# Second attention: head pairs in half rows of the array, maxima and scores in groups, three banks for maxima

## The chip, the cores and the metric

One Trainium2 chip, all 8 cores. Each core computes 256 of the 2048 tokens (half of one of four batch entries) and exchanges nothing with the others. The metric is the device time in microseconds of the slowest core. The engines are called PE (TensorE), DVE (VectorE), ACT (ScalarE), POOL (GpSimd) and SP (the queue that issues the DMAs).

## The reference

Four blocks follow one another on x (4 x 512 tokens x 512), each added to x:

```
x = x + xattn0(layernorm(x), ctx)          # softmax of q.k over 512 x 512, one head
x = x + ffn0(layernorm(x))                 # 512 -> 2048 -> 512, gelu, router weight
x = x + xattn1(layernorm(x), ctx, pos)     # 32 heads of 16, axial rope on q and k
x = x + ffn1(layernorm(x))                 # weights rounded to -1, 0, 1 times their mean
```

The change touches the third. For each of 32 heads of 16 dimensions: logits = q k / 4 over 512 keys, w = softmax(logits), output = w v, and then a product with Wout and a bias. The second block takes all tokens, since the capacity equals the 512 of the input.

## The kernel before

All work of an engine is issued in an order written out by hand; semaphores tie the engines together. The second attention is cut into 16 units: a unit u is four heads of one tile of 128 queries (two tiles, eight quads of heads). Queries and keys are kept as stacks of 64 rows for each head: the rounded value, its rest and copies, so that one product in the single-pass format gives nearly full precision, and two rows that hold the negated maximum of the query (its rounded value and rest) against rows of ones in the key stack. A pair of heads fills 128 rows. The key stacks `kst` hold two heads in 128 rows. The query stacks `qst` (a ring of 8 units) have 128 columns for each head with the other head's 64 rows zero (set once by a memset, line 985), so that a product over all 128 rows gives one head's result.

The events of a unit, with their lines:
- S: two transposes (L578) of the staged queries into a bank, copied by ACT into the two halves of the rows (L782, L783).
- M0 to M3: the scores of one head with queries in partitions and 512 keys in columns (L586), of which DVE takes the maximum, negated (L1021).
- R: POOL splits the four maxima (L1164, L1166), PE transposes them (L592), ACT copies the rows (L802), and SP sends two DMAs (L370) that put them into the query stack.
- QK0 to QK3: scores of 128 keys for four heads with keys in partitions (L608, two products of 256 columns), shifted by the maximum; ACT takes the exponential of the 512 columns (L809). Banks 0 and 1 are filled in turn.
- AV: products with the values and a column of ones (L619), four heads in four column groups, into bank 4 at columns of `u % 4`; ACT copies them (ots, L814).
- O: PE transposes them (L624) into bank 2, DVE takes the reciprocal of the sum (L1050) and multiplies (L1052).
- T: a block of the attention output is transposed (L637), ACT rounds it (ath, L820), DVE takes the rest (atl, L1056).
- OP: the product of such a block with Wout (L551 to L556 by L383).

The order of all engines around the change is the one list ATTENTION: START, then one step for each unit, then a tail. Each engine passes through the list and issues what is its own of an event. A step u of before holds the maxima of unit u + 3, the scores of unit u, AV of u - 1 and O of u - 2, and small pieces of other work (FILL_MID, FILL: the rounding of the last weights TW on DVE, the OP parts, the layer norm of the last block):

```python
order = m[0] + [("QK", u, 0)] + m[1] + [("QK", u, 1)] + m[2] + [("O", u - 2, 0), ("QK", u, 2)] + FILL_MID.get(u, [])
order += [("AV", u - 1, 0)]
order += m[3][:1] + [("T", i, k) for i in range(T) for k in range(KF) if u == QUADS * i + 2 * k + 3]
order += m[3][1:] + [("QK", u, 3)] + FILL.get(u, [])
```

The banks of the 8-bank accumulator are assigned by psum_plan: for each use, its bank and how many uses stand before it. wait_bank waits until the earlier uses of the bank are read, group until this use is filled, wait_read until this use is read.

Of the kernel before, what the change touches and what calls it, by code (L numbers as in the profile page):

```python
# [22 lines left out]
P = 128  # L23
# [27 lines left out]
SCORE_BANKS = 2  # L51
# [14 lines left out]
def maxima_chunk(u):  # L66

    return [[("M", u, 0)], [("M", u, 1)], [("S", u + 1, 0), ("M", u, 2)], [("M", u, 3), ("R", u - 1, 0)]]


def attention_step(u):


    m = maxima_chunk(u + LEAD)
    order = m[0] + [("QK", u, 0)] + m[1] + [("QK", u, 1)] + m[2] + [("O", u - 2, 0), ("QK", u, 2)] + FILL_MID.get(u, [])
    order += [("AV", u - 1, 0)]
    order += m[3][:1] + [("T", i, k) for i in range(T) for k in range(KF) if u == QUADS * i + 2 * k + 3]
    order += m[3][1:] + [("QK", u, 3)] + FILL.get(u, [])
    if u + LEAD >= UNITS:
        order = [("QK", u, 0), ("QK", u, 1), ("O", u - 2, 0)] + FILL_MID.get(u, []) + [("AV", u - 1, 0)] + m[3][1:]  # L80
        order += [("T", i, k) for i in range(T) for k in range(KF) if u == QUADS * i + 2 * k + 3]
        order += [("QK", u, 2), ("QK", u, 3)] + FILL.get(u, [])
    return [e for e in order if e[0] in FILL_KINDS or 0 <= e[1] < UNITS]
# [9 lines left out]
START = [("LV", 2, 1), ("S", 0, 0), ("KC", 6, 0), ("M", 0, 0), ("S", 1, 0), ("KC", 7, 0), ("TA", 0, 0), ("M", 0, 1), ("LN", 2, 1),  # L93
         ("M", 0, 2), ("M", 0, 3)]
START += [("M", 1, 0), ("M", 1, 1), ("X3T", 1, 0), ("S", 2, 0), ("TA", 0, 1), ("M", 1, 2), ("R", 0, 0), ("TA", 0, 2), ("M", 1, 3),
          ("QP", 1, 0), ("X3R", 1, 0)]
START += [("M", 2, 0), ("S", 3, 0), ("TA", 0, 3), ("QP", 1, 1), ("M", 2, 1), ("M", 2, 2), ("R", 1, 0), ("M", 2, 3), ("QP", 1, 2),
# [4 lines left out]
ATTENTION = START + STEPS  # L102


def psum_plan():

    order = [("QKP", 0, 0), ("QKP", 1, 1)]
    order += [("KP", 0, 6), ("KP", 1, 7)]
    order += [("E", i, 2 + i) for i in range(CT)]
    order += [("KP", 2, 0), ("KP", 3, 1)]  # L110
    order += [("XT", i, 6 + i) for i in range(T)]
    order += [("AT", k, 2 + k) for k in range(CT)]
    order += [("XM", 0, 0), ("XM", 1, 1)]
# [5 lines left out]
    start = iter((2, 0, 6, 7) * LEAD)  # L119
    maxima = 0  # L120
    for kind, u, n in ATTENTION:
        if kind == "M":
            order.append((kind, (u, n), next(start) if u < LEAD else 6 + maxima % 2))
            maxima += 1
        elif kind in ("S", "R"):
            order.append((kind, u, 5))
        elif kind in ("O", "TS"):
            order.append((kind, u, 2))
        elif kind == "T":
            order.append((kind, (u, n), 2))  # L130
# [16 lines left out]
def build(nc, t):  # L147
    with ExitStack() as ctx:
# [6 lines left out]
        def overlay(name, words, *lives):  # L155

            out = {}
            for n, life in enumerate(lives):
                with ExitStack() as stack:
# [65 lines left out]
                    [("wt", [P, WT_RING, 4 * P], F32), ("qstpad", [P, 2 * CH], F32), ("qst", [P, RING, 2, 2, P], F32R)])  # L225
# [54 lines left out]
        nm_hi, nm_lo, qst_zero = sem("nm_hi"), sem("nm_lo"), sem("qst_zero")  # L280
# [45 lines left out]

        def three(ah, al, bh, bl):
            return ((ah, bh), (ah, bl), (al, bh))
# [5 lines left out]
        def _(sp):  # L334
# [31 lines left out]
            for u in range(UNITS):  # L366
                wait_read(sp, "R", u)
                for h in range(2):
                    r = 64 * h + ROW_MAX
                    sp.dma_start(f32(qst[r:r + 2, u % RING, :, h, :]), mrow[2 * h:2 * h + 2, u % 2]).then_inc(row_dma[u % 2], 16)  # L370
# [9 lines left out]
        def _(pe):  # L380
# [191 lines left out]
            def event(kind, u, n):  # L572
# [8 lines left out]
                elif kind == "M":  # L581
# [4 lines left out]
                    pe.matmul(wait_bank(pe, "M", (u, n)), qst[:, u % RING, n // 2, n % 2, :], kst[:, 2 * q + n // 2, :],  # L586
# [7 lines left out]
                elif kind == "QK":  # L594
                    number = CT * u + n
                    if n == 0:
                        pe.wait_ge(row_dma[u % 2], 32 * (u // 2 + 1))
                    if number < SCORE_BANKS:

                        for m in START:  # L600
                            if m[0] == "M" and PLAN["M", m[1:]][0] == number:
                                wait_read(pe, "M", m[1:])
                            elif m[0] == "X3T" and PLAN["X3T", m[1]][0] == number:
                                wait_read(pe, "X3T", m[1])
                    else:
                        pe.wait_ge(exp_done, number - SCORE_BANKS + 1)
                    for pr in range(2):
                        mm = pe.matmul(bank[number % SCORE_BANKS][:, pr * 2 * P:(pr + 1) * 2 * P], kst[:, 2 * q + pr, cols(n)],  # L608
                                       qst[:, u % RING, pr].rearrange("p h n -> p (h n)"), start=True, stop=True)
                    mm.then_inc(scores_ready, 1)  # L610
                elif kind == "AV":
                    if u == 0:
                        pe.wait_ge(av_zero, 1)
                    else:
                        pe.wait_ge(ot_done, u)
                    pe.wait_ge(exp_done, CT * (u + 1))
                    for k in range(CT):
                        for h in range(4):
                            mm = pe.matmul(bank[4][32 * h:32 * h + HD + 1, cols(u % 4)], va[:, k, 4 * q + h, :],  # L619
                                           wt[:, (CT * u + k) % WT_RING, cols(h)], start=(k == 0), stop=(k == CT - 1))  # L620
                    mm.then_inc(av_done, 1)
                elif kind == "O":
                    pe.wait_ge(ot_done, u + 1)
                    pe.transpose(wait_bank(pe, "O", u)[:, 0:P], ots[:, u % 2, :], ident).then_inc(filled("O", u), 1)  # L624
                elif kind == "TS":
                    pe.wait_ge(t_abs, KF)
                    pe.wait_ge(const_set, 1)
                    pe.matmul(wait_bank(pe, "TS", 0)[:, 0:KF], ones[:], scl[:, 0:KF], start=True, stop=True).then_inc(filled("TS", 0), 1)

            def tile_event(kind, i, k):  # L630
# [7 lines left out]
                elif kind == "OP":  # L638
                    output_part(i, k)
                elif kind == "HOT":  # L640
                    wait_read(pe, "R", UNITS - 1)
                    for _ in range(KEEP_UP):
                        pe.matmul(bank[PLAN["R", UNITS - 1][0]], kst[:, 0, 0:P], kst[:, 0, :], start=True, stop=True)
# [11 lines left out]
            pe.wait_ge(qst_zero, 1)  # L655
# [11 lines left out]
        def _(act):  # L667
# [112 lines left out]
            def stacks(u):  # L780
                src = group(act, "S", u)[:, 0:2 * P].rearrange("p (a n) -> p a n", a=2)
                act.activation(qst[0:64, u % RING, :, 0, :], src[0:64], ACT.Copy)  # L782
                act.activation(qst[64:P, u % RING, :, 1, :], src[64:P], ACT.Copy).then_inc(emptied("S", u), 1)  # L783

            for kind, u, n in ATTENTION:
                if kind == "S":
                    if u == 0:
                        act.wait_ge(qst_zero, 1)
# [15 lines left out]
                elif kind == "QK":  # L804
                    number = CT * u + n
# [3 lines left out]
                    act.activation(wt[:, number % WT_RING, :], bank[number % SCORE_BANKS], ACT.Exp, scale=float(HD) ** -0.5).then_inc(exp_done, 1)  # L809
                elif kind == "AV":  # L810
# [3 lines left out]
                    act.activation(ots[:, u % 2, :], bank[4][:, cols(u % 4)], ACT.Copy).then_inc(ot_done, 1)  # L814
# [11 lines left out]
        def _(dve):  # L826
# [158 lines left out]
            dve.memset(f32(qst[:].rearrange("p r a h n -> p (r a h n)")), 0.0).then_inc(qst_zero, 1)  # L985
# [33 lines left out]
            for kind, u, n in ATTENTION:  # L1019
# [27 lines left out]
                elif kind == "O":  # L1047
                    i, q = unit(u)
                    src = group(dve, "O", u)[:, 0:P].rearrange("p (h r) -> p h r", h=4)
# [224 lines left out]
```

## Time and profile before

| what | value |
|---|---|
| median of 3 runs | 202.59 us (201.87 to 202.95) |
| the profiled execution | 201.25 us, span of the slowest core (core 7) 199.4 us |
| PE busy | 176.3 us (88%) |
| DVE busy | 144.8 us (73%) |
| ACT busy | 116.1 us (58%) |
| POOL busy | 116.9 us (59%) |
| maxima L1021, DVE | x64, 42.2 us |
| exponentials L809, ACT | x64, 35.8 us |

The second attention starts with the first S at 111.28 us of the span and its last AV is at 185.87. Busy times are of one execution, on its slowest core. A busy PE is not a PE at its peak: products overlap, and their slots are read from the distance of their starts.

### The profile page before, as it was taken

What the parts mean: (1) busy time and instruction counts of PE and PEld (TensorE: products, weight loads), DVE (VectorE), ACT (ScalarE), POOL (GpSimd) and SP (SyncE); (2) the same over time, 40 slices, a digit from 0 to 9 for tenths busy, and PEclk for the clock granted to TensorE, in tenths of its full rate; (3) what the DMA queues carried; (4) which work ended last, traced back from release to release, by engine and by line L of the source; (5) the groups of instructions that cost most, each with busy time, mean ns of one, the idle gap of its engine ahead of it and who ended that gap; (6) DMA issues with size and microseconds to landing.
All of it is one profiled execution on the core that took longest, in us unless ns stands there. A gap on an engine that the chain in (4) does not pass through costs nothing.

```text
span 199.4 us, 3862 instructions; the slowest of 8 cores (195.3 to 199.4 us)
## 1 busy us (share of the span) xinstructions
PE 176.3 (88%) x1386; PEld 144.3 (72%) x1386; DVE 144.8 (73%) x240; ACT 116.1 (58%) x233; POOL 116.9 (59%) x183
## 2 busy tenths in 40 slices
PE   7799399999939954969999979999999999999784
PEld 6378298869927954859887757778878888768473
DVE  0888962779999999893241798689887898653263
ACT  3156384245983033543823688989887798778310
POOL 3242990199999999999043877656855740003030
PEclk9999757999975995899999999999999999999999
DMA  4999500198631140023005300000000000000002
GB/s 92 337 269 346 182 5 0 58 283 293 209 156 59 28 184 0 3 56 155 0 0 210 109 0 2 4 1 5 3 4 4 4 1 5 1 5 5 0 4 101
DMA packets 4210, 15.85 MB, mean 80 GB/s; under 512 B 480, under 2 KB 1248, under 8 KB 2784
## 3 DMA queue, kind: packets, MB, share of 16 engines
q1 hardware_dynamic: 4192, 15.62, 24.0%
q8 instruction: 11, 0.18, 0.4%
q14 instruction: 7, 0.06, 0.1%
HBM read 15.02 MB, written 0.52 MB: 78 GB/s over the span
## 4 chain that ended last, share of the span: by engine, by line
PE 57%; POOL 24%; DVE 6%; ACT 6%; issue 3%; DMA 2%; SPq 0%; ACTq 0%; POOLq 0%; DVEq 0%
PE banks L383 20%; PE banks L586 8%; PE banks L608 8%; PE banks L619 8%; POOL rbuf L1104 6%; POOL kstg L1122 4%; POOL kr L1112 4%; POOL kr L1109 3%; POOL x L1192 3%; DMA wqk<-in_wqk 2%; PE banks L433 2%; POOL kstg L1120 2%; POOL kstg L1119 2%; PE banks L442 2%; PE banks L501 1%
## 5 line engine op out<-in xcount | busy, mean ns | idle before, releaser
L1021 DVE TENSOR_REDUCE nmx<-banks 128x1 f32<-128x512 f32 x64 | 42.2, 687 | 9.5 <-PE banks L586 8.3
L809 ACT ACTIVATE wt<-banks 128x512 f32<-128x512 f32 x64 | 35.8, 588 | 3.9 <-PE banks L608 2.4
L608 PE MATMUL banks<-qst,kst 128*128 128x256 f32 x128 | 27.9, 306 | 0.5 <-ACT wt L809 0.5
L586 PE MATMUL banks<-kst,qst 128*128 128x512 f32 x64 | 28.0, 449 | 0.3 <-DVE nmx L1021 0.2
L608 PEld LDWEIGHTS banks<-qst,kst 128*128 128x128 f32 x128 | 20.3, 189 | 5.5 <-ACT wt L809 2.8
L1078 POOL TENSOR_TENSOR rstd<-veps,small_sb 128x1 f32<-128x1 f32 x8 | 4.4, 552 | 29.0 <-DVE veps L875 29.0
L383 PE MATMUL banks<-x2h,w1h 128*128 128x256 f32 x64 | 18.3, 286 | 0.1
L383 PE MATMUL banks<-x2l,w1h 128*128 128x256 f32 x64 | 18.1, 283 | 0.0
L383 PE MATMUL banks<-x2h,w1l 128*128 128x256 f32 x64 | 18.1, 283 | 0.0
L383 PE MATMUL banks<-w2h,gh 128*128 128x512 f32 x32 | 14.9, 465 | 3.1 <-ACT w2h L704 3.1
L619 PE MATMUL banks<-wt,va 128*17 128x128 f32 x512 | 17.1, 274 | 0.4 <-ACT wt L809 0.4
L738 ACT ACTIVATE g<-banks,small_sb 128x256 f32<-128x256 f32 x16 | 6.7, 472 | 16.4 <-PE banks L383 16.3
L1164 POOL TENSOR_SCALAR nms<-nmx 128x4 fp32r<-128x4 f32 x16 | 3.2, 198 | 22.1 <-DVE nmx L1021 22.1
L586 PEld LDWEIGHTS banks<-kst,qst 128*128 128x128 f32 x64 | 11.9, 187 | 4.8 <-issue 2.8
L749 ACT ACTIVATE kst<-banks 128x512 fp32r<-128x512 f32 x16 | 8.7, 598 | 10.6 <-PE banks L501 10.6
L619 PEld LDWEIGHTS banks<-wt,va 128*17 128x17 f32 x512 | 12.6, 97 | 2.7 <-issue 1.1
L383 PE MATMUL banks<-w2l,gh 128*128 128x512 f32 x32 | 14.2, 444 | 0.0
L383 PE MATMUL banks<-w2h,gl 128*128 128x512 f32 x32 | 14.0, 437 | 0.0
L936 DVE TENSOR_TENSOR w2l<-w2r,w2h 128x2048 fp32r<-128x2048 f32 x4 | 12.8, 3227 | 0.0
L1122 POOL TENSOR_TENSOR kstg<-kr,kstg 128x256 fp32r<-128x256 f32 x8 | 12.4, 1552 | 0.7
L383 PEld LDWEIGHTS banks<-x2h,w1h 128*128 128x128 f32 x64 | 12.2, 191 | 0.5 <-issue 0.5
L1119 POOL TENSOR_SCALAR kstg<-kr 128x256 fp32r<-128x256 f32 x8 | 8.1, 1011 | 7.7 <-PE banks L501 7.7
(182 smaller groups left out, 472.4 us busy)
## 6 DMA issues: line engine op xcount, KB each, us to landing
w1r<-in_w SPq DMA_DIRECT2D x4, 1024.0 KB, 12.9
w2r<-in_w SPq DMA_DIRECT2D x4, 1024.0 KB, 8.6
wkv<-in_wkv SPq DMA_DIRECT2D x2, 512.0 KB, 7.5
w1r<-in_l_wq SPq DMA_DIRECT2D x1, 1024.0 KB, 5.9
w2r<-in_l_wout SPq DMA_DIRECT2D x1, 1024.0 KB, 5.9
w2r<-in_l_wt SPq DMA_DIRECT2D x1, 1024.0 KB, 6.0
ct<-in_ctx SPq DMA_DIRECT2D x2, 256.0 KB, 4.6
x<-in_x SPq DMA_DIRECT2D x1, 512.0 KB, 6.8
```

Of the source, the lines that this page charges most:

```text
L383: mm = pe.matmul(dst, a_, b_, start=(first and n == 0), stop=(last and n == len(terms) - 1))
L586: pe.matmul(wait_bank(pe, "M", (u, n)), qst[:, u % RING, n // 2, n % 2, :], kst[:, 2 * q + n // 2, :], start=True, stop=True).then_inc(fil ...
L608: mm = pe.matmul(bank[number % SCORE_BANKS][:, pr * 2 * P:(pr + 1) * 2 * P], kst[:, 2 * q + pr, cols(n)], qst[:, u % RING, pr].rearrange(" ...
L619: mm = pe.matmul(bank[4][32 * h:32 * h + HD + 1, cols(u % 4)], va[:, k, 4 * q + h, :], wt[:, (CT * u + k) % WT_RING, cols(h)], start=(k == ...
L749: act.activation(kst[:, n, :], group(act, "KT", n), ACT.Copy).then_inc(emptied("KT", n), 1)
L809: act.activation(wt[:, number % WT_RING, :], bank[number % SCORE_BANKS], ACT.Exp, scale=float(HD) ** -0.5).then_inc(exp_done, 1)
L936: dve.tensor_tensor(w2l[c % SLOTS][:], w2r[c % SLOTS][:], f32(w2h[c % SLOTS][:]), ALU.subtract).then_inc(w2_los, 1)
L1021: dve.tensor_reduce(nmx[:, u, n:n + 1], group(dve, "M", (u, n)), AX.X, ALU.max, negate=True).then_inc(emptied("M", (u, n)), 1)
L1104: last = pool.tensor_tensor(r2[:, :, :, e], z2[:, :, :, 1 - e], sind[:, i, :, e].unsqueeze(1).to_broadcast([P, H, 2 * HALF]), ALU.mult)
L1112: pool.tensor_tensor(kr[:, i, :], kr[:, i, :], rbuf[:, 0, :], ALU.add).then_inc(k_rope, 1)
L1119: pool.tensor_scalar(sv[:, :, :, 1, :], src, 1.0, 0.0, ALU.mult, ALU.add)
L1122: pool.tensor_tensor(sv[:, :, :, 2, :], src, f32(sv[:, :, :, 0, :]), ALU.subtract).then_inc(kst_done, 1)
```

## The change

- Query stacks are plain: `qst` loses the axis of the head. ACT copies S in one instruction. The memset of the stacks on DVE and its semaphore go.
- A maxima product takes 64 of the 128 rows, the half of its head; M0 and M1 (M2 and M3) follow each other, into different banks. The maxima rotate over banks 5, 6, 7; S, R, T and TS use bank 2; O uses columns 256 to 383 of bank 4, whose first 256 columns AV uses in turn, and AV(u) gets a wait for the reading of O(u - 1).
- The scores of a unit are two groups (QK0, QK1) of 256 keys. A group has eight products of 128 columns over 64 rows; those of even heads go to bank 0, those of odd heads to bank 1. A group waits until both exponentials of the group before are done, and ACT starts after the whole group is there. AV reads the weights in the new order.
- A step is S, M0, M1, QK0, T, O, FILL_MID, AV, R, M2, M3, QK1, FILL; without maxima (the last three steps) it is QK0, O, FILL_MID, AV, R, T, QK1, FILL. T comes a step later than before where there are maxima, and ahead of O.

```diff
+    v = u + LEAD
+    t = [("T", i, k) for i in range(T) for k in range(KF) if u - (v < UNITS) == QUADS * i + 2 * k + 3]
+    if v < UNITS:
+        order = [("S", v + 1, 0), ("M", v, 0), ("M", v, 1), ("QK", u, 0)] + t + [("O", u - 2, 0)] + FILL_MID.get(u, [])
+        order += [("AV", u - 1, 0), ("R", v - 1, 0), ("M", v, 2), ("M", v, 3), ("QK", u, 1)] + FILL.get(u, [])
+    else:
+        order = [("QK", u, 0), ("O", u - 2, 0)] + FILL_MID.get(u, []) + [("AV", u - 1, 0), ("R", v - 1, 0)] + t
+        order += [("QK", u, 1)] + FILL.get(u, [])
...
+MAXIMA_BANKS = (5, 6, 7)
+SINGLE_BANK = {"S": 2, "R": 2, "T": 2, "TS": 2, "O": 4}
...
+        def half_rows(h):
+            return slice(64 * h, 64 * (h + 1))
...
-                    pe.matmul(wait_bank(pe, "M", (u, n)), qst[:, u % RING, n // 2, n % 2, :], kst[:, 2 * q + n // 2, :],
+                    rows = half_rows(n % 2)
+                    pe.matmul(wait_bank(pe, "M", (u, n)), qst[rows, u % RING, n // 2, :], kst[rows, 2 * q + n // 2, :],
...
+                        pe.wait_ge(exp_done, CT * u + PAIR * n)
+                    for k in range(PAIR):
+                        for pr in range(2):
+                            for h in range(2):
+                                rows = half_rows(h)
+                                mm = pe.matmul(bank[h][:, cols(2 * k + pr)], kst[rows, 2 * q + pr, cols(PAIR * n + k)],
+                                               qst[rows, u % RING, pr, :], start=True, stop=True)
...
                         pe.wait_ge(ot_done, u)
+                    if u >= 1:
+                        wait_read(pe, "O", u - 1)
                     pe.wait_ge(exp_done, CT * (u + 1))
...
-                act.activation(qst[0:64, u % RING, :, 0, :], src[0:64], ACT.Copy)
-                act.activation(qst[64:P, u % RING, :, 1, :], src[64:P], ACT.Copy).then_inc(emptied("S", u), 1)
+                act.activation(qst[:, u % RING], src, ACT.Copy).then_inc(emptied("S", u), 1)
...
-                    act.wait_ge(scores_ready, number + 1)
+                    act.wait_ge(scores_ready, CT * u + PAIR * (n + 1))
...
-            dve.memset(f32(qst[:].rearrange("p r a h n -> p (r a h n)")), 0.0).then_inc(qst_zero, 1)
```

## Rows read from the trace of the kernel before

**Rows 1.** Stages, 127.7 to 173.0: length, busy PE, PEld, DVE, ACT, POOL; clock; DMA

```profile
127.70:173.00 45.30, 45.11 (x560) 36.35 (x564) 37.89 (x83) 38.41 (x93) 23.81 (x67) 1.00 0.01 3
```

**Rows 2.** Chain of waits: start us, us, what; the AV of some units

```profile
127.70 1.00 PE banks L619 x32
...
139.70 1.00 PE banks L619 x32
...
144.11 1.00 PE banks L619 x32
...
173.02 1.00 PE banks L619 x32
```

**Rows 3.** Timeline, 147.4 to 156.5: start us, us, engine, line, operation

```profile
150.44 0.40 PE L586 MATMUL banks<-kst,qst 128*128 128x512 f32 x1
...
150.68 0.40 PE L608 MATMUL banks<-qst,kst 128*128 128x256 f32 x2
...
150.88 1.97 DVE L1021 TENSOR_REDUCE nmx<-banks 128x1 f32<-128x512 f32 x3 [0.67 <-PE banks L586]
...
152.39 1.07 PE L619 MATMUL banks<-wt,va 128*17 128x128 f32 x32
...
153.39 0.50 PE L586 MATMUL banks<-kst,qst 128*128 128x512 f32 x1
...
153.75 0.37 PE L592 MATMUL banks<-ident_r,nms 128*128 128x128 f32 x2
...
153.96 0.47 PE L608 MATMUL banks<-qst,kst 128*128 128x256 f32 x2
```

**Rows 4.** Groups by line and form, 130 to 175: count, busy us, mean ns, idle before

```profile
L1021 DVE TENSOR_REDUCE nmx<-banks 128x1 f32<-128x512 f32 x44 | 29.3, 687 | 6.8 <-PE banks L586 5.9
...
L820 ACT ACTIVATE ath<-banks 128x128 fp32r<-128x128 f32 x5 | 1.4, 278 | 1.1 <-PE banks L637 1.1
```

**Rows 5.** Timeline, 171 to 200

```profile
175.92 0.27 PE L624 MATMUL banks<-small_sb,ots 128*128 128x128 f32 x1
...
176.22 0.18 DVE L1050 RECIPROCAL rinv<-banks 128x4 f32<-128x4 f32 x1 [1.05 <-PE banks L624]
176.44 0.22 DVE L1052 TENSOR_TENSOR atok<-banks,rinv 128x64 f32<-128x64 f32 x1
...
178.73 0.89 PE L608 MATMUL banks<-qst,kst 128*128 128x256 f32 x4
...
179.24 1.08 ACT L809 ACTIVATE wt<-banks 128x512 f32<-128x512 f32 x2 [0.18 <-PE banks L608]
...
184.64 1.09 ACT L809 ACTIVATE wt<-banks 128x512 f32<-128x512 f32 x2
...
185.87 1.07 PE L619 MATMUL banks<-wt,va 128*17 128x128 f32 x32 [0.42 <-ACT wt L809]
```

**Rows 6.** Chain of waits: eight transposes of a key stack

```profile
100.80 0.63 PE banks L501 x8
```

**Rows 7.** Timeline, 81 to 88, and the tile of the staged keys (min/median/max ns)

```profile
81.21 6.65 POOL L1122 TENSOR_TENSOR kstg<-kr,kstg 128x256 fp32r<-128x256 f32 x1
81.66 3.47 DVE L985 MEMSET qst<- 128x4096 f32 x1 [0.80 <-issue]
...
84.20 1.93 ACT L704 ACTIVATE w2h<-w2r 128x2048 fp32r<-128x2048 f32 x1
...
87.91 0.87 PE L501 MATMUL banks<-ident_r,kstg 128*128 128x128 f32 x8 [1.56 <-POOL kstg L1122]
...
L1122 POOL TENSOR_TENSOR kstg<-kr,kstg x8: 732/738/6646, 76.3 to 105.8; 128x256 fp32r<-128x256 f32 x8
```

**Rows 8.** Timeline, 109 to 128: the first copy of the first S

```profile
111.71 0.38 ACT L782 ACTIVATE qst<-banks 64x256 fp32r<-64x256 f32 x1 [1.28 <-PE banks L578]
```

**Rows 9.** Stages of 2 us around two idle times of PE, columns as in rows 1

```profile
56.00:58.00 2.00, 0.00 (x0) 0.00 (x0) 2.00 (x1) 2.00 (x3) 1.92 (x2) 0.93 0.03 8
86.00:88.00 2.00, 0.44 (x3) 0.09 (x2) 2.00 (x2) 0.13 (x1) 2.00 (x2) 1.00 0.00 0
```

More of the change, by code:

```diff
@@ L50 @@
 STAGE_RING = 4
-SCORE_BANKS = 2
+PAIR = 2
 LEAD = 3
@@ L63 @@
 SM_ALL = SM_MHALF + 1
-def maxima_chunk(u):
-    return [[("M", u, 0)], [("M", u, 1)], [("S", u + 1, 0), ("M", u, 2)], [("M", u, 3), ("R", u - 1, 0)]]
 def attention_step(u):
[L74 to L82, printed above, removed]
+    v = u + LEAD
[6 more added lines that the diff above has]
+        order += [("QK", u, 1)] + FILL.get(u, [])
     return [e for e in order if e[0] in FILL_KINDS or 0 <= e[1] < UNITS]
@@ L118, in psum_plan @@
     order += [("X3T", 0, 0), ("QP", 0, 1), ("KT", 2 * QUADS - 2, 3), ("KT", 2 * QUADS - 1, 1)]
-    start = iter((2, 0, 6, 7) * LEAD)
     maxima = 0
@@ L122, in psum_plan @@
         if kind == "M":
-            order.append((kind, (u, n), next(start) if u < LEAD else 6 + maxima % 2))
+            order.append((kind, (u, n), MAXIMA_BANKS[maxima % 3]))
             maxima += 1
[L125 to L130, printed above, removed]
+        elif kind in SINGLE_BANK:
+            order.append((kind, (u, n) if kind == "T" else u, SINGLE_BANK[kind]))
         elif kind == "OP" and n == 0:
@@ L594, in event @@
                 elif kind == "QK":
-                    number = CT * u + n
                     if n == 0:
                         pe.wait_ge(row_dma[u % 2], 32 * (u // 2 + 1))
[L598 to L604, printed above, removed]
-                    else:
[L606 to L610, printed above, removed]
+                    if u == 0 and n == 0:
+                        wait_read(pe, "X3T", 1)
+                    else:
+                        pe.wait_ge(exp_done, CT * u + PAIR * n)
[5 more added lines that the diff above has]
+                                               qst[rows, u % RING, pr, :], start=True, stop=True)
+                                if k == PAIR - 1 and pr == 1:
+                                    mm.then_inc(scores_ready, 1)
                 elif kind == "AV":
@@ L618, in event @@
                         for h in range(4):
-                            mm = pe.matmul(bank[4][32 * h:32 * h + HD + 1, cols(u % 4)], va[:, k, 4 * q + h, :],
-                                           wt[:, (CT * u + k) % WT_RING, cols(h)], start=(k == 0), stop=(k == CT - 1))
+                            mm = pe.matmul(bank[4][32 * h:32 * h + HD + 1, cols(u % 2)], va[:, k, 4 * q + h, :],
+                                           wt[:, (CT * u + PAIR * (k // PAIR) + h % 2) % WT_RING, cols(2 * (k % PAIR) + h // 2)], start=(k == 0), stop=(k == CT - 1))
                     mm.then_inc(av_done, 1)
@@ L623, in event @@
                     pe.wait_ge(ot_done, u + 1)
-                    pe.transpose(wait_bank(pe, "O", u)[:, 0:P], ots[:, u % 2, :], ident).then_inc(filled("O", u), 1)
+                    pe.transpose(wait_bank(pe, "O", u)[:, cols(2)], ots[:, u % 2, :], ident).then_inc(filled("O", u), 1)
                 elif kind == "TS":
@@ L640, in tile_event @@
                 elif kind == "HOT":
-                    wait_read(pe, "R", UNITS - 1)
+                    wait_read(pe, "M", (UNITS - 1, 3))
                     for _ in range(KEEP_UP):
-                        pe.matmul(bank[PLAN["R", UNITS - 1][0]], kst[:, 0, 0:P], kst[:, 0, :], start=True, stop=True)
+                        pe.matmul(bank[PLAN["M", (UNITS - 1, 3)][0]], kst[:, 0, 0:P], kst[:, 0, :], start=True, stop=True)
                 elif kind == "X4T":
@@ L654, in _ @@
             second(3, 1, (1, 2, 3)).then_inc(filled("F2", 1), 1)
-            pe.wait_ge(qst_zero, 1)
             event("S", 0, 0)
@@ L804, in _ @@
                 elif kind == "QK":
-                    number = CT * u + n
-                    act.wait_ge(scores_ready, number + 1)
+                    act.wait_ge(scores_ready, CT * u + PAIR * (n + 1))
                     if u >= 2:
                         act.wait_ge(av_done, u - 1)
-                    act.activation(wt[:, number % WT_RING, :], bank[number % SCORE_BANKS], ACT.Exp, scale=float(HD) ** -0.5).then_inc(exp_done, 1)
+                    for h in range(2):
+                        act.activation(wt[:, (CT * u + PAIR * n + h) % WT_RING, :], bank[h], ACT.Exp,
+                                       scale=float(HD) ** -0.5).then_inc(exp_done, 1)
                 elif kind == "AV":
@@ L813, in _ @@
                         group(act, "O", u - 2)
-                    act.activation(ots[:, u % 2, :], bank[4][:, cols(u % 4)], ACT.Copy).then_inc(ot_done, 1)
+                    act.activation(ots[:, u % 2, :], bank[4][:, cols(u % 2)], ACT.Copy).then_inc(ot_done, 1)
                 elif kind == "X3T":
@@ L1048, in _ @@
                     i, q = unit(u)
-                    src = group(dve, "O", u)[:, 0:P].rearrange("p (h r) -> p h r", h=4)
+                    src = group(dve, "O", u)[:, cols(2)].rearrange("p (h r) -> p h r", h=4)
                     dve.reciprocal(rinv[:, u], src[:, :, HD]).then_inc(o_rinv, 1)
```

14 lines of the change are left out of this document (6 added, 8 removed).

## The prediction, made before the changed kernel ran

> **What bounds the kernel now.** I read the row of stages first: in the eleven full steps of the second attention the PE is busy 45.11 of 45.30 us at full clock, the DVE 37.89 and the ACT 38.41 [rows 1]. So PE sets the pace there, and the DVE is not far behind. The chain of waits gives the pace itself, from one start of the products with the values (AV) to the next [rows 2]: 127.70 to 139.70 is three steps of 4.00; 139.70 to 144.11 is one step of 4.41 that holds an output part (OP); all eleven, to AV(11) at 173.02, take 45.32; the four steps from there to AV(15) at 185.87 [rows 5] take 12.85. The timeline of one step shows how these are filled [rows 3]: a maxima product takes a slot of 0.24 (150.44 to 150.68), AV 1.00 (152.39 to 153.39), a pair of transposes 0.21 (153.75 to 153.96). In this kernel a transposed output (O) is never waited for by the PE until much later: its bank is not AV's.
>
> **What the change removes on PE.** Per step two slots of 0.24, if the two heads of a pair really run side by side in the two halves of the rows. The scores now are sixteen products of 128 columns instead of eight of 256. Side by side, a pair costs at least the 0.08 that a load and stream of 128 columns take in the key transposes (eight in 0.63) [rows 6]: a group (QK0 or QK1) is 4 x 0.08 = 0.32, 0.64 in all, where the eight old ones took 4 x 0.24 = 0.96. If the loads go one after the other it is 1.28. No row shows half rows at work; the ends are 0.46 (stream alone, as before, halved) and 1.28, and I take 0.64, the nearest shape. All of this would be worth 0.8 us a step if PE set the pace.
>
> **The wait that it adds.** O now lives in bank 4, the bank of AV, so AV(u-1) gets a wait for the reading of O(u-2). O(u-2) is issued only just ahead of AV in the same step. The DVE reads it, and in its order there stand before this reading the reductions of M0 and M1 of the step, and where there is a T its rest. Behind the waiting AV on PE stand R, M2, M3 and QK1. M2 and M3 are again what the DVE reduces next. So a ring closes through DVE and PE, with nothing overlapping:
> M2 starts to its reduction 0.44 (150.44 to 150.88) [rows 3]; four reductions, M2, M3, M0, M1, three in 1.97 [rows 3] and 0.687 each [rows 4], 4 x 0.67 = 2.70; reciprocal and multiply of O 0.44 (176.22 to 176.66) [rows 5]; the wake of AV 0.14 (exps end at 184.64 + 1.09 = 185.73, AV starts at 185.87) [rows 5]; AV 1.00; R 0.21; the change to half rows 0.12; then M2 again. Sum 5.05.
> Is O itself ready in time? QK1 starts 0.24 after M2; its exps start 0.52 later (three pair slots and a product of 0.28; the old two products took 0.51, 178.73 to 179.24), both take 1.09 [rows 5], wake 0.06: QK0 starts at 1.91 after M2, O at 1.91 + 0.42 + 0.12 = 2.45, readable 0.30 later (175.92 to 176.22) [rows 5], at 2.75. DVE is through its reductions only at 3.14, so the DVE ring decides. M0 and M1, between QK1 and QK0, are hidden in PE's wait for the exps; scores banks are no longer filled alternately, and ACT stands still for each group, but that is a ring of only 4.0 (rival D).
> The 0.12 is the gap in row 153.39 to 153.75, 0.36 with one 0.24 slot in it and a change from product to transpose [rows 3]; ends 0 and 0.21.
> The Trainium skill (TensorEngine Tiling (Array Packing), Key Properties) says that a change of tiling mode drains the engine; the new order has six such changes a step where the old had two. In the ring above only one of them counts, so rule and row (0.12) part by some 0.1 a step.
> After a step with an OP (u = 5, 7, 9, 11), M0 comes at 0.24 + 0.32 + 0.12 + 0.72 (three slots of 512 columns) + 0.21 + 0.12 = 1.73, its reduction at 2.17 instead of 1.79: 5.43.
> **Steps with a T** (u = 4, 6, 8, 10, 12). T stands before O now, and its first copy (ath) stands on ACT behind both exps of QK0; the rest of T on DVE waits for it and O's reading stands behind that. From QK0: 0.62 (0.52 and an open load) + 1.09 exps + 0.28 ath [rows 4] + 0.03 + 0.28 rest of T (taken as long as ath) + 0.44 + 0.14 = 2.88 to AV. AV is at 1.91 + 2.88 = 4.79 after M2, and 1.00 + 0.21 + 0.12 later comes the next M2: 6.12.
> Steps 2 to 12: 2 x 5.05 + 5 x 6.12 + 4 x 5.43 = 62.4, against 45.3 [rows 2]: +17.1.
>
> **The last four steps** have no maxima, so only O's round trip and the exps count. AV(12): 1.33 (AV, R, change) + 1.91 + 1.42 (QK0 0.42, change 0.12, O 0.30, 0.44, 0.14) = 4.66. AV(13): behind AV(12) ACT has three copies (ots, row maxima, ath) ahead of QK1's exps: QK0 to QK0 4.70. AV(14): 1.42 + 1.00 + 0.12 + 0.52 + 1.09 + 0.06 = 4.21. AV(15) waits for both last exps: 3.0. Sum 16.6 against 12.85: +3.7.
>
> **The memset of the stacks** is gone. It holds DVE for 3.47 us from 81.66, and the GpSimd subtraction begun at 81.21 takes 6.65 [rows 7], through it and through the DVE subtraction behind it; its median over the eight is 0.738, and PE stood 1.56 us waiting for it at 87.91 [rows 7]. Without it the DVE subtraction (between the memset's end at 85.13 and the GpSimd's at 87.86, so under 2.7 us) starts at 81.7, DVE then waits for ACT's rounding till 84.20 + 1.93 = 86.13 [rows 7], and GpSimd is through by about 85, before PE asks at 87.91 - 1.56 = 86.35. From 87.91 to the first S transposes at 111.28 PE works with one gap of 0.2, so all 1.56 comes forward. Ends: 0 and 2. The Trainium skill (SBUF — State Buffer, Who interferes with whom) says that a DVE instruction with two SBUF inputs blocks a GpSimd one that reads; the trace agrees in that the 6.65 outlasts the memset.
>
> **The start.** S's two copies of 0.38 on ACT (the first at 111.71) become one [rows 8]; three such pairs lie on the chain between 111.3 and 123.3: -1.1 (ends 0 and -1.5). Their other savings, the maxima by pairs and three banks for four, are off it: there the DVE reduces one after another.
> R comes right behind AV, and the row DMAs on SP follow R's copy; their reader is QK0 two steps later, over 8 us off, so they cost nothing; nor does the longer contiguous row they write. GpSimd's split of the maxima is over some 3 us after M2, R at 4.7.
>
> **Sum.** +17.1 + 3.7 - 1.56 - 1.1 = +18.1. The profiled execution took 201.25, so 219.4; it lies 1.3 below the median 202.59, and I put the median after at 220.
>
> **Rivals.**
> A. Half rows load one after the other (0.64 a group). In plain steps QK0 slides to 2.24 and O is readable at 3.4: +0.3; T steps +0.6; last steps +0.4: +2 +3 +1.6, about 227. For it: loads and products were in one stream always; against: AV's 32 products of four heads pass in 1.00, 0.03 each. By the Trainium skill (TensorE: Matmul & The Clock Gate, Packing small matmuls) loads of other rows overlap products in flight, and the sum stays as forecast.
> B. DVE is free when O comes, since M0 and M1 reach it sooner than reckoned. Then O's own round trip closes a ring through PE and ACT: QK0 0.42, change 0.12, O to AV 0.30 + 0.44 + 0.14 = 0.88, AV 1.00, R 0.21, change 0.12, M2 with M3 0.24, QK1 to exps 0.52, exps 1.09, wake 0.06 = 4.66, some 5.3 with a T: eleven steps 54.5, last four +2.5: 54.5 - 45.3 + 2.5 - 2.7 = +9, 210. Against it: 2.70 of reductions have to fit between M2 and O at 2.45.
> C. The clock falls. PE stands still for up to 2.2 us between O and AV in T steps and 1.1 in others. After 3 us of idleness (PE 0.00 busy in 56 to 58) the clock fell, but not after the 1.56 (86 to 88, PE busy 0.44 of 2.00, clock 1.00) [rows 9]. At 1.2 GHz AV, R and M2 cost about 1.2 more in the ring: +13 to +20, 233 to 240.
> D. The other side: the wait on O's reading holds nothing up, and PE gets from O to AV in 0.24 as it would without it. The ring of B is then 4.66 - 0.64 = 4.02 against 4.12 on average now: -1 over the steps, last steps +1.5, with the two savings 199 to 200.5. It decides while AV comes no more than about 0.2 us later than that (0.1 from the steps, 2.66 less 1.5 over fifteen steps another 0.08); the forecast has it 1.0 later in plain steps. For it: the old order let O be read at leisure, and rows of DVE show it 16% idle. Against it: the DVE's reciprocal and multiply alone are 0.44, and the count that AV waits for is that of the O just issued.
> That the half rows don't run side by side at all for the maxima changes little: M3's reduction waits for M2's anyway.
>
> **Chances.** The forecast (215 to 224) 0.60; A 0.12; B 0.14; C 0.06; D 0.08. D is split: faster by over 0.5% 0.05 (about what a measurement tells from no change), within 0.5% 0.03; so slower 0.92. Range 209 to 229, which leaves out C, D and the ends of A.
>
> **What would show it.** Right: in the waits, PE (AV or its loads) waiting for the DVE's multiply of O, some 1.1 us in plain and 2.1 in T steps; the DVE waiting for the M2 product; the AV starts 5.0 to 6.2 apart, alternating; PE busy near 60% in these stages; the GpSimd subtraction at 81 shortened to under 4 us and the S transposes some 1.5 earlier. Wrong: AV starts about 4 apart with no such wait (D), half-row loads at twice the slots (A), a clock of 0.5 in the stage (C).

## The result, and the profile after

The changed kernel takes 254.9 us (median of 5, 251.43 to 259.13) against 202.59: the ratio is 1.2477, 95% interval 1.2391 to 1.2564. The direction was forecast, the size was not: 220 was predicted, and 254.9 lies beyond the range's end of 229. (Some medians, that of the changed kernel among them, contain slower executions with some cores at a lower clock; the ratios leave these out, so 1.2477 is not 254.9 by 202.59.)

From the page after: the span, and the clock granted in 40 slices of it.

```profile
span 251.6 us, 4072 instructions; the slowest of 8 cores (248.6 to 251.6 us)
...
PEclk9798799987986999997855555559755555557869
```

Three stages of the kernel after (length; busy PE, PEld, DVE, ACT, POOL; clock; DMA): first S to AV(0), AV(0) to AV(15), the end.

```profile
107.22:125.78 18.56, 15.90 (x93) 10.61 (x92) 14.34 (x24) 11.18 (x28) 13.57 (x44) 0.87 0.10 30
125.78:235.47 109.69, 91.61 (x853) 67.55 (x851) 44.33 (x102) 46.69 (x106) 24.92 (x71) 0.57 0.01 2
235.47:251.60 16.13, 11.90 (x82) 9.78 (x82) 5.33 (x13) 1.15 (x3) 1.84 (x2) 0.79 0.10 33
```

The same stages of the kernel before, which stood at full clock in all three:

```profile
111.25:127.63 16.38, 14.34 (x85) 10.79 (x84) 14.36 (x25) 14.14 (x35) 13.60 (x44) 1.00 0.09 33
127.63:185.87 58.24, 56.86 (x733) 45.53 (x732) 44.10 (x102) 48.64 (x117) 26.12 (x71) 1.00 0.01 3
185.87:199.40 13.53, 9.31 (x82) 7.38 (x82) 5.39 (x14) 1.15 (x3) 1.81 (x2) 1.00 0.11 39
```

Of the 52.2 us that the span grew, 51.5 are in the middle stage, 2.2 in the start, 2.6 in the end; what lies ahead is 4.0 shorter. Of that, 2.5 was gained before the place of the memset, where the two kernels do the same: the first staged key is at 68.8 instead of 71.3. It is not part of the change. The granted clock of the middle stage, 1.00 before, is 0.57: mostly the level of 1.2 GHz. That is what the prediction named as the sign of its rival C. The DVE and the ACT work about as long as before in it and are idle the rest.

The chain of waits after, with the AV of units 2 to 7 (start us, us), which answers to [rows 2]:

```profile
140.64 1.91 PE banks L616 x32
...
148.93 1.91 PE banks L616 x32
...
157.02 1.91 PE banks L616 x32
...
165.32 1.91 PE banks L616 x32
...
172.20 1.07 PE banks L616 x32
...
178.42 1.49 PE banks L616 x32
```

One AV takes 1.91 at the lower level and 1.07 at the higher. Steps with a T or an output part ahead are 8.1 to 8.3 apart at the lower level, a step with neither 7.2 (133.42 to 140.64). Of the eleven full steps only 172.20 to 178.42, where the clock had come back, is at full clock: 6.22, with a T. The timeline ahead of 165.32, answering to [rows 5]:

```profile
163.45 0.42 PE L621 MATMUL banks<-small_sb,ots 128*128 128x128 f32 x1
...
164.26 0.28 ACT L814 ACTIVATE ath<-banks 128x128 fp32r<-128x128 f32 x1
164.57 0.29 DVE L1049 TENSOR_TENSOR atl<-banks,ath 128x128 fp32r<-128x128 f32 x1 [1.27 <-ACT ath L814]
164.78 0.17 DVE L1043 RECIPROCAL rinv<-banks 128x4 f32<-128x4 f32 x1
164.99 0.23 DVE L1045 TENSOR_TENSOR atok<-banks,rinv 128x64 f32<-128x64 f32 x1
...
165.32 1.91 PE L616 MATMUL banks<-wt,va 128*17 128x128 f32 x32 [1.45 <-issue]
```

This is the wait as predicted for a step with a T: AV starts 0.10 after the DVE's multiply of O, which stands behind T's rest, which stands behind ACT's ath, which stands behind two exponentials. PE idled 1.45. (The row says "issue": the releaser isn't inferred; the multiply ends at 165.22.)

### The profile page after: what moved, and what is told of

Its sections match the earlier page's. It is cut to its first block, busy times and chain, and to the rows that moved or that the text cites. A ratio compares the mean times of both kernels' runs of the same rounds, so it can differ in the third digit from the quotient of the medians.

```text
span 251.6 us, 4072 instructions; the slowest of 8 cores (248.6 to 251.6 us)
## 1 busy us (share of the span) xinstructions
PE 211.0 (84%) x1514; PEld 165.3 (66%) x1514; DVE 138.0 (55%) x239; ACT 110.9 (44%) x217; POOL 111.0 (44%) x183
## 4 chain that ended last, share of the span: by engine, by line
PE 72%; issue 11%; DVE 7%; ACT 7%; DMA 2%; POOL 0%; SPq 0%; DVEq 0%; ACTq 0%; POOLq 0%
PE banks L379 32%; PE banks L616 11%; PE banks L602 10%; PE banks L583 5%; ACT wt L802 4%; PE banks L589 2%; PE banks L497 2%; PE banks L621 2%; DMA wqk<-in_wqk 2%; PE banks L429 2%; DVE xn L877 2%; DVE nmx L1014 1%; PE banks L438 1%; PE banks L634 1%; DVE nmax L894 1%
## 5 line engine op out<-in xcount | busy, mean ns | idle before, releaser
L1014 DVE TENSOR_REDUCE nmx<-banks 128x1 f32<-128x512 f32 x64 | 41.0, 686 | 46.1 <-PE banks L583 46.1
L802 ACT ACTIVATE wt<-banks 128x512 f32<-128x512 f32 x64 | 34.8, 595 | 30.2 <-PE banks L602 30.2
L616 PE MATMUL banks<-wt,va 128*17 128x128 f32 x512 | 27.6, 384 | 14.3 <-issue 13.3
L602 PEld LDWEIGHTS banks<-qst,kst 64*128 64x128 f32 x256 | 29.5, 294 | 10.4 <-issue 8.1
L616 PEld LDWEIGHTS banks<-wt,va 128*17 128x17 f32 x512 | 19.6, 130 | 19.9 <-issue 18.4
L602 PE MATMUL banks<-qst,kst 64*128 64x128 f32 x256 | 29.6, 372 | 3.5 <-ACT wt L802 2.8
L583 PE MATMUL banks<-kst,qst 64*128 64x512 f32 x64 | 23.6, 689 | 0.9 <-DVE nmx L1014 0.8
L808 ACT ACTIVATE ots<-banks 128x128 f32<-128x128 f32 x16 | 4.4, 277 | 30.2 <-PE banks L616 30.2
L583 PEld LDWEIGHTS banks<-kst,qst 64*128 64x128 f32 x64 | 9.0, 250 | 5.7 <-issue 1.5
L379 PEld LDWEIGHTS banks<-x2l,w1h 128*128 128x128 f32 x64 | 12.3, 192 | 0.0
```

Of the source, the lines that this page charges most:

```text
L379: mm = pe.matmul(dst, a_, b_, start=(first and n == 0), stop=(last and n == len(terms) - 1))
L583: pe.matmul(wait_bank(pe, "M", (u, n)), qst[rows, u % RING, n // 2, :], kst[rows, 2 * q + n // 2, :], start=True, stop=True).then_inc(fill ...
L602: mm = pe.matmul(bank[h][:, cols(2 * k + pr)], kst[rows, 2 * q + pr, cols(PAIR * n + k)], qst[rows, u % RING, pr, :], start=True, stop=True)
L616: mm = pe.matmul(bank[4][32 * h:32 * h + HD + 1, cols(u % 2)], va[:, k, 4 * q + h, :], wt[:, (CT * u + PAIR * (k // PAIR) + h % 2) % WT_RI ...
L802: act.activation(wt[:, (CT * u + PAIR * n + h) % WT_RING, :], bank[h], ACT.Exp, scale=float(HD) ** -0.5).then_inc(exp_done, 1)
L1014: dve.tensor_reduce(nmx[:, u, n:n + 1], group(dve, "M", (u, n)), AX.X, ALU.max, negate=True).then_inc(emptied("M", (u, n)), 1)
```

## The experiments

The measure for all is the stage from AV(0) to AV(15) of the profiled execution's slowest core; it was 58.2 us before and 109.7 after. A step is the time from one AV to the next.

**Half rows, no wait.** Against the kernel after:

```diff
-MAXIMA_BANKS = (5, 6, 7)
-SINGLE_BANK = {"S": 2, "R": 2, "T": 2, "TS": 2, "O": 4}
+MAXIMA_BANKS = (6, 7)
+SINGLE_BANK = {"S": 2, "R": 2, "T": 2, "TS": 2, "O": 5}
...
-                    if u >= 1:
-                        wait_read(pe, "O", u - 1)
```

> The changed kernel with O in bank 5 of its own, the maxima in banks 6 and 7, and no wait of AV for the reading of O; half rows stay. Two theories of why PE has the clock of 1.2 GHz in the second attention. I: PE stands idle in the ring O, DVE, AV. Then without the wait the clock stays at 1.0 granted, AV starts are 4.1 to 4.4 us apart, and the time is 200 to 206 us. H: products on half the rows don't keep the clock up. Then it stays at 0.5, only the 0.6 to 1.4 us of waiting leave each step of 8.1, and the time is 235 to 245.

Measured: 224.9 us (219.4 to 232.9), stage 74.9. Its row:

```profile
129.28:204.19 74.91, 68.39 (x853) 50.32 (x852) 46.03 (x102) 46.38 (x106) 25.94 (x71) 0.85 0.01 3
```

The clock came between the two theories: 1.00 in the middle steps, 0.50 and 0.81 in the first two, 0.56 to 0.73 in three of the last four. Without the waits half rows do not bring the clock down to what it is in the changed kernel. At full clock the steps are 4.44 and 4.78 in turn, longer than the 3.94 and 4.41 before.

**Full rows, with the wait.** The kernel after with padded stacks again, products over 128 rows:

```diff
-                    rows = half_rows(n % 2)
-                    pe.matmul(wait_bank(pe, "M", (u, n)), qst[rows, u % RING, n // 2, :], kst[rows, 2 * q + n // 2, :],
+                    pe.matmul(wait_bank(pe, "M", (u, n)), qst[:, u % RING, n // 2, n % 2, :], kst[:, 2 * q + n // 2, :],
...
-                            for h in range(2):
-                                rows = half_rows(h)
-                                mm = pe.matmul(bank[h][:, cols(2 * k + pr)], kst[rows, 2 * q + pr, cols(PAIR * n + k)],
-                                               qst[rows, u % RING, pr, :], start=True, stop=True)
+                            mm = pe.matmul(bank[k][:, pr * 2 * P:(pr + 1) * 2 * P], kst[:, 2 * q + pr, cols(PAIR * n + k)],
+                                           qst[:, u % RING, pr].rearrange("p h n -> p (h n)"), start=True, stop=True)
```

> The changed kernel with full-row products: zero-padded query stacks as before (two copies of S; the memset behind the last subtraction of the DVE), maxima over 128 rows, the two scores groups as four products of 256 columns each; order, banks and AV's wait for O as in the changed kernel. I (idleness): the clock falls as in the changed kernel, 245 to 262 us. H (half rows): the clock stays at 1.0 and the ring of DVE and PE that the prediction sums decides: AV starts 5.1 to 6.3 apart, 219 to 228 us.

Measured: 232.5 us (ratio 1.1558, 1.151 to 1.1607), between the two again. Stage 90.6:

```profile
127.08:217.65 90.57, 67.84 (x736) 52.73 (x735) 44.80 (x102) 49.97 (x116) 24.67 (x71) 0.87 0.01 2
```

Order and waits are those of the kernel after, and yet the clock is 0.87 where that one's is 0.57. So the rows of the products matter beside idleness. (The busy shares, 75% here and 84% there, can't be set against each other: a product lasts nearly twice as long at the lower level.)

Idleness counts as well. With full rows only, the clock fell behind the waiting of three of the five steps with a T, in each of which PE is busy 4.1 of 6.4 us, and came back within the step that followed:

```profile
140.00:145.00 5.00, 2.70 (x29) 2.01 (x31) 3.32 (x8) 2.98 (x7) 2.70 (x9) 0.92 0.02 4
145.00:150.00 5.00, 5.00 (x44) 3.85 (x36) 1.99 (x4) 2.37 (x6) 1.15 (x6) 0.74 0.00 1
150.00:155.00 5.00, 3.59 (x49) 2.72 (x48) 3.72 (x8) 3.28 (x8) 1.91 (x5) 1.00 0.01 2
```

Its chain at full clock shows the ring that the prediction summed:

```profile
164.23 1.07 PE banks L612 x32
...
169.69 0.18 ACT ath L814
169.87 0.02 issue
169.89 0.29 DVE atl L1050
170.18 0.10 DVE rinv L1044
170.28 0.02 issue
170.30 0.24 DVE atok L1046
...
170.63 1.07 PE banks L612 x32
...
175.89 1.07 PE banks L612 x32
```

That is 6.40 with a T and 5.26 with an OP ahead. Of the two steps with neither, one is 5.04 (132.84 to 137.88) and the first of all is 5.76, both at full clock.

**Extra products that fill PE's waiting.** Against the kernel after (maxima in banks 6 and 7):

```diff
+                    with_t = u + 2 in (4, 6, 8, 10, 12)
+                    for _ in range(8 if with_t else 4):
+                        pe.matmul(bank[5], kst[:, 0, 0:P], kst[:, 0, :], start=True, stop=True)
...
+                    if u > 0 and n == 0:
+                        for _ in range(2):
+                            pe.matmul(bank[5], kst[:, 0, 0:P], kst[:, 0, :], start=True, stop=True)
```

> The changed kernel with extra products whose results nobody reads, over all rows and 512 columns, into bank 5 (the maxima in banks 6 and 7): four between O and AV, eight in steps with a T, two ahead of QK0. They fill PE's waiting. If the prediction's sum was right apart from the clock, the clock is 1.0 in the attention, AV starts are 5.1 to 6.4 apart, and the time is 219 to 226. If half rows hold the clock down whatever else PE does, it stays at 0.5 and the extra products make it over 255.

Measured: 238.4 us (ratio 1.1852, 1.1796 to 1.1908). The clock is as expected, so half rows do not hold it down whatever else PE does. The time is not as expected: the steps are 6.03 and 7.07 in turn, and PE is busy nearly throughout, so the extra products delay what they stand ahead of.

```profile
130.31:221.77 91.46, 87.73 (x960) 61.39 (x959) 44.88 (x102) 46.29 (x106) 24.64 (x71) 1.00 0.01 2
```

Even with that added work it is faster than the changed kernel (a ratio to before of 1.1852 against 1.2477, some 13 us): the clock is worth more than the work.

**The same extra products over 64 rows.**

```diff
-                        pe.matmul(bank[5], kst[:, 0, 0:P], kst[:, 0, :], start=True, stop=True)
+                        pe.matmul(bank[5], kst[0:64, 0, 0:P], kst[0:64, 0, :], start=True, stop=True)
```

> As the run with the extra products, which kept the clock at 1.0 (238.4 us), but the extra products take 64 rows instead of 128: the same columns, the same time on PE, half the array. Theory H' (half rows count for less than full ones in what keeps the clock): the clock falls again in the attention, below 0.8 over the kernel, 255 us or more. Rival I' (only that PE is busy counts): clock 0.94, 236 to 241 us.

Measured: 271.2 us (269.5 to 278.6); over the cores the clock of the profiled execution is 0.79 to 0.89, on the slowest core in the stage 0.65, and whole stretches of it stand at 0.50:

```profile
129.69:252.96 123.27, 120.42 (x961) 86.64 (x959) 45.45 (x103) 46.56 (x106) 25.00 (x72) 0.65 0.01 2
```

The number of products and columns is the same; only the rows differ. It is not the changes of tiling mode either: this run has seven a step, the run with full rows eight. The chain shows what the low clock looks like (start us, us; the AV of units 3, 9 and 10):

```profile
155.75 1.84 PE banks L619 x32
...
218.95 1.84 PE banks L619 x32
...
226.37 1.00 PE banks L619 x32
```

From 144 to 222 of the span this core stands at 0.50 while PE is busy all the time, and behind that at 1.00 with products of the same kinds; core 0 of the same execution is back at 1.00 from 159 on. So a busy PE is not enough, and rival I' falls. But the rows also say what half rows do and what they don't: they did not bring the clock down for good. In the two profiled executions the clock fell at 144 on this core, and at 197 to 218 on four others, where it fell on no core with full rows. And once low it stayed low for up to 78 us, where in the attention of all full-row runs here it was back within 14 us, mostly within 7.

**Both taken out.** Full rows, no wait, the rest of the changed order:

> The changed kernel with both taken out: full-row products and zero-padded stacks, O in bank 5 without AV's wait, maxima in banks 6 and 7. Theory: waiting and half rows each take something from PE's activity, and either one alone leaves the clock between (0.90 granted in both single runs). With both out the clock is 1.0 through the attention (0.94 to 0.96 over the kernel, as before); the rest is the order itself: AV starts 4.5 to 5.0 apart, 207 to 215 us. Rival: the clock dips come from the start of the attention alone (there the maxima now wait for banks), whatever the rows: dips stay, 218 to 230.

Measured: 214.6 us (ratio 1.0529, 1.0441 to 1.0617), stage 69.7:

```profile
127.54:197.25 69.71, 61.94 (x736) 46.61 (x735) 46.02 (x102) 49.84 (x116) 24.68 (x71) 0.98 0.01 3
```

The clock holds but for two of the last four steps. Steps are 4.64 and 4.83: this is the order's own price, 11.5 us over the stage (a small part of it the low clock of those two), which I put down to the scores in groups that PE and ACT take by turns (no run takes these out).

**O at the head of the step**, with the wait kept and three maxima banks:

```diff
-        order = [("S", v + 1, 0), ("M", v, 0), ("M", v, 1), ("QK", u, 0)] + t + [("O", u - 2, 0)] + FILL_MID.get(u, [])
+        order = [("S", v + 1, 0), ("O", u - 2, 0), ("M", v, 0), ("M", v, 1), ("QK", u, 0)] + t + FILL_MID.get(u, [])
```

> The changed kernel with the event O moved to the head of the step, ahead of M0 and M1 on all engines; AV's wait for its reading stays, half rows and three maxima banks too. Theory: the DVE reads O ahead of the two reductions and AV no longer waits; steps at full clock 4.0 to 4.6, but half rows still leave the clock unsteady as in the run without the wait: 205 to 225 us. Rival: the wait is not what held AV (the exponentials do): 245 or more.

> The changed kernel with full rows and with O at the head of the step: the wait is met early, three maxima banks. If rows and wait are the whole cause, what is left is the order with scores in groups, a ring of QK0, AV, QK1 and exponentials: clock 1.0 in the attention, AV starts 4.3 to 4.8 apart, 204 to 212 us. Rival: a further cost in the change that neither covers: over 215.

Measured with half rows: 224.0 us (220.9 to 237.3), stage 77.5 at a clock of 0.80, steps at full clock 4.33 and 4.64. With full rows: 212.5 us (ratio 1.0534, 1.0482 to 1.0586), just above the 204 to 212 expected; stage 72.3, middle steps 4.51 and 4.85. The two stages:

```profile
127.40:204.88 77.48, 69.11 (x852) 52.12 (x851) 46.64 (x103) 46.06 (x106) 26.13 (x72) 0.80 0.01 3
...
124.60:196.93 72.33, 60.70 (x736) 47.40 (x736) 46.29 (x102) 49.41 (x116) 26.04 (x71) 0.93 0.01 3
```

So the wait costs by where O stands, behind the two reductions and, in steps with a T, behind T's rest; moved ahead of them it is met before AV. In steps at full clock half rows are 0.2 shorter than full ones here, and 0.20 and 0.05 shorter in the two runs without the wait (4.44 and 4.78 against 4.64 and 4.83); that is all they give. The clock in the full-row run was not 1.0 throughout but 0.93: it dips in the last steps, where PE still waits.

**The wait alone, in the kernel before:**

```diff
                         pe.wait_ge(ot_done, u)
+                        wait_read(pe, "O", u - 1)
```

> The kernel before with one edit: AV(u-1) also waits for the DVE's reading of O(u-2), which stays in bank 2; order, rows and banks as before. O is issued 0.4 us ahead of AV, and the DVE has three reductions of the step before it. Theory of the prediction's ring, with full rows: AV starts 4.8 to 5.6 apart, +9 to +16 us, 210 to 218; PE idle up to 1 us a step, which full rows can bear: clock 0.93 or more over the kernel. Rival: idleness alone brings the clock down: under 0.90 and over 222.

Measured: ratio 1.0567 (1.0485 to 1.0649), profiled stage 70.3 against 58.2, steps 4.84 and 5.32 in turn:

```profile
127.93:198.24 70.31, 57.86 (x732) 45.95 (x732) 44.19 (x102) 48.99 (x117) 26.17 (x71) 1.00 0.01 3
```

PE is idle for 12.4 us of it, up to 0.84 at a time ahead of AV, and the clock stays at 1.00: among full rows these short waits did not bring it down. The longer ones of the steps with a T, in the run with full rows and the wait, did.

**Half rows alone, in the kernel before,** for the maxima only:

```diff
-                    pe.matmul(wait_bank(pe, "M", (u, n)), qst[:, u % RING, n // 2, n % 2, :], kst[:, 2 * q + n // 2, :],
+                    rows = slice(64 * (n % 2), 64 * (n % 2) + 64)
+                    pe.matmul(wait_bank(pe, "M", (u, n)), qst[rows, u % RING, n // 2, n % 2, :], kst[rows, 2 * q + n // 2, :],
```

> The kernel before with one edit: the maxima products take the 64 rows of their head (the other rows held zeros), in the old order, alone among full-row products. Nothing waits more. It adds up to eight changes of tiling mode a step and takes rows from the array. Mode changes alone, at 0.05 to 0.12 each: +5 to +11 us at full clock, 206 to 213. If half rows also pull the clock down: clock under 0.90 and over 215. If neither costs: 200 to 203.

Measured: 233.7 us (226.4 to 237.1); the cores of one execution differ, 212.5 to 224.6, with their clocks, also within one die. The cores of the first die:

```profile
core 0: 212.6 us, clock 0.952
core 1: 212.5 us, clock 0.944
core 2: 223.6 us, clock 0.901
core 3: 224.6 us, clock 0.886
```

```profile
125.00:135.00 10.00, 10.00 (x25) 5.93 (x24) 4.32 (x7) 4.65 (x10) 4.22 (x15) 0.50 0.00 1
135.00:145.00 10.00, 10.00 (x56) 6.43 (x56) 4.05 (x10) 4.51 (x10) 3.49 (x10) 0.50 0.01 2
145.00:155.00 10.00, 10.00 (x95) 6.34 (x94) 5.92 (x13) 6.43 (x17) 3.06 (x10) 0.86 0.01 2
155.00:165.00 10.00, 10.00 (x102) 6.60 (x101) 7.05 (x16) 7.19 (x17) 4.69 (x14) 1.00 0.01 2
```

(The four lines are core 3's stages in the attention, with columns as above.) PE is busy 10.00 of 10.00 us in each, at 0.50 until about 148 and at 1.00 from there to the end of the attention. Here too the fall is shared and the return is not: on core 0 the clock fell as well (0.83 in 115 to 125) but was back after some 3 us. From there on its timeline is at full clock and gives the price of a change of tiling mode, that is of the row count for which the array is set:

```profile
152.34 0.50 PE L587 MATMUL banks<-kst,qst 64*128 64x512 f32 x1
152.77 0.50 PE L609 MATMUL banks<-qst,kst 128*128 128x256 f32 x2
153.20 0.49 PE L587 MATMUL banks<-kst,qst 64*128 64x512 f32 x1
```

Slots of 0.43 where [rows 3] have 0.24: 0.19 for a change between these neighbours, where the prediction took 0.12. Steps grew from 3.94 and 4.41 to 4.87 and 5.48; by the two orders a step has seven more changes, so 0.13 to 0.15 each on average. Both halves of the expectation came true, the time of changes alone on cores such as core 0 (212.6), the lower clock on the rest, though each change cost more than the 0.05 to 0.12 expected.

**The memset moved, in the kernel before.** First behind the last weight subtraction, then behind the last split of the hidden values:

> The kernel before with the memset of the query stacks moved behind the DVE's last weight subtraction, where the DVE stood idle 2.75 us. Theory: the memset held GpSimd's key subtraction, for which PE stood 1.56 us: 1.0 to 1.6 us faster, the GpSimd subtraction under 3.5 us instead of 6.65. Rival: the subtraction of the DVE behind it blocks GpSimd as long: no gain, or 0.5 slower since the memset now ends at about 91.5 plus 2.

> The kernel before with the memset of the stacks moved behind the last split of the hidden values, where DVE stands idle 3.4 us and GpSimd 6.3 us. The first move (behind the last weight subtraction) gave 0.57% although it still held one GpSimd operation for 2.2 us. Theory: 1.3 to 1.7 us faster than before (ratio 0.992 to 0.9935). Rival: the addition of the second block's output behind it on the DVE comes 0.3 to 1 us late and PE waits: 0 to 0.6 us faster.

Measured: ratios 0.9943 (0.9921 to 0.9966) and 0.9931 (0.988 to 0.9983). Both beat both kernels, by 1.1 and 1.4 us of 202; they don't differ beyond their intervals. After the first move the subtraction that had taken 6.65 [rows 7]:

```profile
80.80 2.29 DVE L932 TENSOR_TENSOR w1l<-w1r,w1h 128x2048 fp32r<-128x2048 f32 x1 [0.30 <-ACT w1h L700]
80.85 2.85 POOL L1122 TENSOR_TENSOR kstg<-kr,kstg 128x256 fp32r<-128x256 f32 x1
```

It still lasts through the DVE subtraction, no more through the memset. So the removal of the memset was the part of the change that paid. Which GpSimd operations a memset holds stays open: in the same trace a subtraction of this kind, begun 0.09 us before the moved memset (89.28, 3.47 us), took its usual 0.74, and a rounding begun within it at 91.08 took 2.21 instead of 0.40.

## Why the prediction was wrong, point by point

**The clock was the step that failed.** The forecast took PE's slots at 2.4 GHz and held the fall for a rival (C, chance 0.06, +13 to +20 us), argued from lengths of idleness alone: a fall after 3 us, none after 1.56, and waits of up to 2.2 held to be nearly safe. This failed in two ways. The waits of the T steps brought the clock down even among full rows. And half rows were weighed only as a matter of slots, while among them the clock falls more often and stays down longer. The two causes together do more than their sum. Over the stage, in the changed order, with the clock of it:

| | full rows | half rows |
|---|---|---|
| no wait | 69.7 us, 0.98 | 74.9 us, 0.85 |
| wait | 90.6 us, 0.87 | 109.7 us, 0.57 |

The wait alone adds 20.9, half rows alone 5.2, both 40.0 over the order's own 69.7. Each figure is of one execution, and the runs without the wait also have two maxima banks where the others have three. Rival C's price was too small even so: it gave a step 1.2 us. By the steps, AV lasts 0.84 longer (1.07 to 1.91), and the scores, the maxima and the transposes lengthen too: a step with neither T nor OP went from about 5.0 to 7.2, one behind an OP from 5.3 to 8.1, one with a T from 6.2 to 8.3. Of the 30.7 us between the forecast's stage (62.4 + 16.6 = 79.0) and the 109.7, I take the clock to be nearly all, as the next points show the rest to be small; this is an estimate, as no run has the changed kernel itself at full clock without extra products.

**The ring through DVE and PE was right in mechanism and near in size.** T step: 6.12 forecast, 6.22 in the changed kernel at full clock, 6.40 with full rows. Plain: 5.05 forecast, 5.04 and, in the first step, 5.76 with full rows. After an OP: 5.43 forecast, 5.26. That the place of O's reading behind the DVE's other work costs the time, and not the wait as such, is shown by the move of O. The wait alone in the old kernel gave 12.1 over the stage.

**Half rows side by side.** In the changed kernel at full clock:

```profile
173.49 0.50 PE L583 MATMUL banks<-kst,qst 64*128 64x512 f32 x2
173.83 0.56 PE L602 MATMUL banks<-qst,kst 64*128 64x128 f32 x8
174.32 0.36 PE L574 MATMUL banks<-ident_r,qstg 128*128 128x128 f32 x2
```

A pair of maxima takes a slot of 0.34, where two slots of 0.24 would be 0.48, and eight scores products 0.49 with the change of mode after them, where rival A has 0.64 for the products alone: the pairs run side by side for the most part, rival A falls. The change of mode was taken at 0.12; between neighbours in the old kernel it is 0.19.

**The last four steps:** 16.6 forecast, +3.7. They take 24.70 us in the changed kernel and 20.95 with full rows and the wait, against 12.92 before; in both a part is the low clock. With full rows the two at full clock are 5.03 for the 4.66 forecast and 3.07 for 3.0; the other two are not separated further.

**The start:** -1.1 forecast, +2.2 measured. The copies did merge, but PE falls to 0.51 in 114 to 116 of the span after waiting for ACT and for maxima banks (three where there were four), and four products of the query projection take 1.83 instead of 0.92. The saving of the copies is not seen by itself.

**The memset:** -1.56 forecast; 1.1 and 1.4 with their intervals. The place was right, the size nearly.

**Rival D** priced the order at 4.0 a step without the wait. It is 4.33 and 4.64 with half rows and O early, and 4.64 and 4.83 with full rows and no wait. Had the wait cost nothing, the kernel would still have been slower; the chance of a faster one rested on a ring 0.3 to 0.6 too short for half rows.

Not tried: half rows for the scores alone, and how much of the effect on the clock belongs to each kind of product. Why products over half the rows keep the clock down stays open.

## What to carry to other kernels

Where packing turns a full-row product into two half-row ones, reckon with the clock as well as with the slots: padding with zeros cost 0.05 to 0.2 us a step at full clock here. In the packed form, where PE also waited, the clock fell to 1.2 GHz more often and stayed there longer, which took the gain back many times (stages of 109.7 against 90.6 with the wait, 74.9 against 69.7 without). A resource shared to free a bank makes a wait; look at what stands before the reader in its engine's order, and move the producer up there before judging the sharing. A memset on the DVE beside GpSimd work is worth moving to where GpSimd is idle: it gave 1.1 and 1.4 us here.

## What the runs showed of the hardware that was not expected

- With half-row products about, the clock once fallen comes back late, though PE is busy: the stage's mean was 0.65 with half-row extra products (PE busy 120.4 of 123.3 us) and 1.00 with full-row ones (87.7 of 91.5). One core stood at 0.50 for 78 us and then at 1.00 with products of the same kinds. Core 3 of the old kernel with half-row maxima stood at 0.50 for some 27 us while busy all of the time, core 0 of the same execution for about 3.
- A change between 64-row and 128-row products cost 0.13 to 0.19 us at full clock, two of them more than the 0.24 that one saved maxima slot gives. The Trainium skill (TensorEngine Tiling (Array Packing), Key Properties) says that such a change drains the engine; the trace agrees in that it costs this time, and does not show the draining itself.
- The Trainium skill (TensorE: Matmul & The Clock Gate, Part 1) says that the clock is set by how busy PE has been of late. The runs with full rows agree: 0.98 in the stage without the wait, 0.87 with it. Those with half rows do not follow from it: 0.50 for 10.00 of 10.00 us busy. By the trace, being busy is not all that the clock goes by.
